# Keeping a graph convolution's attention scores in PSUM from relu to the attention's products, and writing the mask to PSUM

**Profiler page.** The page is one execution under the profiler, slowest core; times in us unless marked ns, Lnnn a source line. Parts: engine busy times, 40 slices in busy tenths (PEclk is TensorE's granted clock), DMA queues, the critical chain, the costliest instruction groups (busy, mean ns, idle before and its releaser), DMA issues.

```text
span 2039.1 us, 25479 instructions
## 1 busy us (share of the span) xinstructions
PE 1911.1 (94%) x8196; PEld 1544.1 (76%) x8196; DVE 1722.2 (84%) x2939; ACT 959.4 (47%) x1376; POOL 1561.3 (77%) x1316
## 2 busy tenths in 40 slices
PE   0949989999999999999999999999999999999997
PEld 0427867887788877887788877888778888888886
DVE  7796999999979999899989999799989787643333
ACT  0315544645455454545445554544546454444442
POOL 0105877888788888887888878888888888888886
PEclk9979999999999999999999999999999999999999
DMA  9847989799998999999998999999998889989996
GB/s 357 303 159 221 306 268 265 205 314 291 317 270 230 332 296 320 227 281 305 313 288 218 325 288 324 245 253 329 300 263 202 230 221 234 232 218 235 231 232 174
DMA packets 150082, 541.45 MB, mean 266 GB/s; under 512 B 17088, under 2 KB 17600, under 8 KB 149952
## 3 DMA queue, kind: packets, MB, share of 16 engines
q1 hardware_dynamic: 113088, 405.59, 57.3%
q0 software_dynamic: 36864, 134.23, 34.5%
HBM read 405.54 MB, written 134.22 MB: 265 GB/s over the span
## 4 chain that ended last, share of the span: by engine, by line
PE 57%; DVE 37%; issue 3%; DMA 2%; POOL 0%; ACT 0%; POOLq 0%; SPq 0%; DVEq 0%; ACTq 0%
PE ps_y L337 14%; PE ps_y L338 14%; PE ps_y L339 14%; DVE low L621 6%; DVE o_sb L685 6%; DVE y_lo L678 5%; DVE xs L568 5%; DVE rest L630 5%; PE ps_out L361 4%; PE ps_out L363 4%; PE ps_out L362 4%; DVE work L600 3%; DVE adj_lo L638 2%; DMA stage<-x_time_dram 2%; DVE prob L634 1%
## 5 line engine op out<-in xcount | busy, mean ns | idle before, releaser
L530 POOL TENSOR_TENSOR o_sb<-o_sb,x_nat 128x512 f32<-128x512 f32 x512 | 660.9, 1327 | 294.1 <-DVE o_sb L685 217.4
L337 PE MATMUL ps_y<-adj_hi,xt_hi 128*128 128x512 f32 x2048 | 804.6, 393 | 26.9 <-DVE adj_lo L638 26.9
L338 PE MATMUL ps_y<-adj_lo,xt_hi 128*128 128x512 f32 x2048 | 800.1, 391 | 0.0
L339 PE MATMUL ps_y<-adj_hi,xt_lo 128*128 128x512 f32 x2048 | 799.8, 391 | 0.0
L520 POOL TENSOR_TENSOR xt_lo<-xt_in,xt_hi 128x512 fp32r<-128x512 f32 x512 | 680.8, 1367 | 75.5 <-ACT xt_hi L473 75.5
L685 DVE TENSOR_TENSOR o_sb<-ps_out,emb_sb 128x512 f32<-128x512 f32 x512 | 330.6, 687 | 267.0 <-PE ps_out L363 266.8
L486 ACT CAST y_hi<-ps_y 128x512 fp32r<-128x512 f32 x512 | 292.5, 584 | 479.0 <-PE ps_y L339 478.6
L337 PEld LDWEIGHTS ps_y<-adj_hi,xt_hi 128*128 128x128 f32 x2048 | 387.1, 189 | 112.3 <-DVE adj_lo L638 30.2
L338 PEld LDWEIGHTS ps_y<-adj_lo,xt_hi 128*128 128x128 f32 x2048 | 386.9, 189 | 81.6 <-issue 1.4
L339 PEld LDWEIGHTS ps_y<-adj_hi,xt_lo 128*128 128x128 f32 x2048 | 386.3, 189 | 81.0
L678 DVE TENSOR_TENSOR y_lo<-ps_y,y_hi 128x512 fp32r<-128x512 f32 x512 | 328.0, 683 | 7.6 <-ACT y_hi L486 7.6
(11 more groups left out here) (89 smaller groups left out, 1116.8 us busy)
## 6 DMA issues: line engine op xcount, KB each, us to landing
xt_in<-xt_dram SPq DMA_DIRECT2D x256, 512.0 KB, 4.7
x_nat<-x_dram POOLq DMA_DIRECT2D x256, 512.0 KB, 7.9
out_dram<-o_sb SPq DMA_DIRECT2D x256, 512.0 KB, 5.1
stage<-x_time_dram SPq DMA_DIRECT2D x224, 512.0 KB, 8.2
stage<-x_dram SPq DMA_DIRECT2D x32, 512.0 KB, 4.4
cw_sb<-cw_dram SPq DMA_DIRECT2D x1, 1024.0 KB, 8.1
cwa_sb<-cwa_dram SPq DMA_DIRECT2D x1, 1024.0 KB, 10.3
memT_sb<-mem_t_dram SPq DMA_DIRECT2D x1, 256.0 KB, 5.6
```

The source lines that it names most:

```text
L337: nc.tensor.matmul(o, xt_hi[:, g % XS, s, i, :], hi, start=i == 0, stop=False)
L338: nc.tensor.matmul(o, xt_hi[:, g % XS, s, i, :], lo, start=False, stop=False)
L339: last = nc.tensor.matmul(o, xt_lo[:, g % XS, s, i, :], hi, start=False, stop=i == NT - 1)
L530: nc.gpsimd.tensor_tensor(o_sb[:, g % OB, s, :], o_sb[:, g % OB, s, :], x_nat[:, g % XN, s, :], ALU.add).then_inc(row_done, 1)
```

**Old kernel.**

| what | value |
|---|---|
| median of 3 runs | 2041.31 us (2040.6 to 2046.1) |
| profiled execution, its own time | 2040.88 us |
| its span in the trace | 2039.1 us |
| PE (TensorE) busy | 1911.1 us, 94% |
| DVE (VectorE) busy | 1722.2 us, 84% |
| POOL (GpSimd) busy | 1561.3 us, 77% |
| ACT (ScalarE) busy | 959.4 us, 47% |
| chain that ended last | PE 57%, DVE 37%, issue 3%, DMA 2% |

**Reference program.**

```python
# B, C, N, T = 8, 128, 512, 64, all float32
xw = einsum('bcnt,dc->bdnt', x, W_w) + W_b
x_in = transpose(xw, (0, 3, 2, 1))
h = x_in.sum(axis=1)
e = h @ a_vec[:c] + transpose(h @ a_vec[c:], (0, 2, 1))
adj1 = softmax(relu(einsum('btnc,mc->bnm', x_in, memory) * scale), axis=-1)
adj2 = softmax(relu(einsum('bnc,bmc->bnm', h, h) * scale), axis=-1)
adj_f = stack([adj1, adj2], axis=-1) @ fc_w[0] + fc_b[0]
adj_w = softmax(e * cw + adj_f * cwa, axis=-1)
_, idx = top_k(adj_w, int(n * 0.8))
adj = adj_w * mask                       # mask is 1 at idx
xh = einsum('bcnt,bnm->bcmt', xw, adj)
xh = einsum('bcnt,cd->bdnt', xh, theta)
out = einsum('bcnt,dc->bdnt', xh, conv_w) + conv_b
return out * emb + x
```

**Patch.** The relu writes back to the PSUM banks that hold the scores, and the maximum reads them there. The first exponential stays in PSUM, the second goes to `work`. The attention's multiply-add reads and writes the first part in PSUM, and its product with `cwa` goes to `work`. The masked tile is written to a bank of `ps_adj`, where ScalarE takes the high part and VectorE the low part. TensorE waits for the attention (`attn_ready`) and the low parts (`alo_ready`) where it waited for the relu before it writes to those banks again. Batch 0 uses a second pair of banks for its odd tiles. The tables move some units.

```diff
--- before.py
+++ after.py
@@ -35,34 +35,41 @@
 MARK = -2.0
 
 
-MAKE = [49, 52, 10, 16]
-SEARCH = [0, 0, 30, 30]
-SPREAD = [30, 30, 30, 30]
+MAKE = [49, 55, 10, 16]
+SEARCH = [3, 3, 31, 31]
+SPREAD = [28, 28, 29, 29]
 MASK = [31, 32, 60, 61]
 
-MAKE_1 = [5, 8, 22, 26]
-SEARCH_1 = [20, 20, 38, 38]
-SPREAD_1 = [18, 18, 20, 20]
-MASK_1 = [38, 39, 59, 60]
+MAKE_0 = [49, 52, 10, 16]
+SEARCH_0 = [0, 0, 30, 30]
+SPREAD_0 = [30, 30, 30, 30]
+
+MAKE_1 = [4, 10, 22, 28]
+SEARCH_1 = [22, 22, 40, 40]
+SPREAD_1 = [16, 16, 19, 19]
+MASK_1 = [38, 39, 60, 61]
 PROJECT_H, PROJECT_WH = 45, 47
 PROJECT_WH_0 = 50
 
 
+def make_at(a, i):
+    if a == 1:
+        return MAKE_1[i]
+    return (a - (2 if i < 2 else 1)) * UNITS + (MAKE_0 if a == 0 else MAKE)[i]
+
+
 def making(b, u, offset):
-
-    tiles = [(b + 2, i) for i in (0, 1) if b + 2 != 1 and MAKE[i] + offset == u]
-    if b + 1 == 1:
-        tiles += [(1, i) for i in range(NT) if MAKE_1[i] + offset == u]
-    else:
-        tiles += [(b + 1, i) for i in (2, 3) if MAKE[i] + offset == u]
-    return [(a, i) for a, i in tiles if 0 <= a < B]
+    return [(a, i) for a in range(b, b + 3) for i in range(NT)
+            if 0 <= a < B and make_at(a, i) + offset == b * UNITS + u]
 
 
 def searching(b, u):
-    start, spread = (SEARCH_1, SPREAD_1) if b + 1 == 1 else (SEARCH, SPREAD)
-    if not 0 <= b + 1 < B:
+    a = b + 1
+    if not 0 <= a < B:
         return []
-    return [(b + 1, i, n) for i in range(NT) for n in range(ROUNDS) if start[i] + n * spread[i] // ROUNDS == u]
+    start = SEARCH_0 if a == 0 else SEARCH_1 if a == 1 else SEARCH
+    spread = SPREAD_0 if a == 0 else SPREAD_1 if a == 1 else SPREAD
+    return [(a, i, n) for i in range(NT) for n in range(ROUNDS) if start[i] + n * spread[i] // ROUNDS == u]
 
 
 def masking(b, u, offset):
@@ -197,6 +204,12 @@
         def wh_banks(r):
             return ps_y[1] if r == 0 else ps_adj
 
+        def score_banks(a, i):
+            return ps_y[0] if a == 0 and i % 2 == 1 else ps_adj
+
+        def masked_bank(i):
+            return ps_adj[:, (0, 1, 1, 0)[i], :]
+
         def sums_done(r):
 
             return CHUNKS * (r + 1 if r == 0 else r)
@@ -274,7 +287,9 @@
 
             def project_h(r):
                 pe.wait_ge(summed, sums_done(r))
-                pe.wait_ge(relu_done, r * NT)
+                if r > 0:
+                    pe.wait_ge(attn_ready, r * NT)
+                    pe.wait_ge(alo_ready, (r - 1) * NT + 2)
                 nc.tensor.matmul(ps_adj[:, 0, :], wT_sb[:, :], xs[:, :], start=True, stop=True).then_inc(h_ps, 1)
 
             def fold_time(j):
@@ -286,6 +301,9 @@
 
             def project_wh(r):
                 pe.wait_ge(h_sb, r + 1)
+                if r == 1:
+                    pe.wait_ge(attn_ready, NT)
+                    pe.wait_ge(alo_ready, 2)
                 banks = wh_banks(r)
                 nc.tensor.matmul(banks[:, 1, :], a_sb[:, 1:2].to_broadcast([P, P]), hT[:, :], start=True, stop=True)
                 for i in range(NT):
@@ -300,15 +318,18 @@
                 if a > 0 and i == 0:
                     pe.wait_ge(erow_ready, a + 1)
                     pe.wait_ge(wh1_ready, a + 1)
-                if i > 0:
-                    pe.wait_ge(relu_done, a * NT + i)
+                if a == 0 and i >= 2:
+                    pe.wait_ge(attn_ready, i - 1)
+                if a > 0:
+                    pe.wait_ge(attn_ready, a * NT + i)
                 if a > 0 and i == (0 if a == 1 else 2):
                     pe.wait_ge(bias_ready, a)
                 tile = slice(i * P, (i + 1) * P)
                 for k, other in enumerate((mem_split, h_split)):
-                    nc.tensor.matmul(ps_adj[:, k, :], h_split[:, 0, tile], other[:, 0, :], start=True, stop=False)
-                    nc.tensor.matmul(ps_adj[:, k, :], h_split[:, 0, tile], other[:, 1, :], start=False, stop=False)
-                    last = nc.tensor.matmul(ps_adj[:, k, :], h_split[:, 1, tile], other[:, 0, :], start=False, stop=True)
+                    o = score_banks(a, i)[:, k, :]
+                    nc.tensor.matmul(o, h_split[:, 0, tile], other[:, 0, :], start=True, stop=False)
+                    nc.tensor.matmul(o, h_split[:, 0, tile], other[:, 1, :], start=False, stop=False)
+                    last = nc.tensor.matmul(o, h_split[:, 1, tile], other[:, 0, :], start=False, stop=True)
                 last.then_inc(s_done, 1)
 
             def side(b, u):
@@ -341,10 +362,10 @@
 
             def sum_bias(b):
                 if b == 0:
-                    pe.wait_ge(relu_done, NT)
+                    pe.wait_ge(exp_done, NT)
                     pe.wait_ge(erow_ready, 2)
                 else:
-                    pe.wait_ge(relu_done, (b + 1) * NT + 2 if b + 1 < B else B * NT)
+                    pe.wait_ge(exp_done, (b + 1) * NT + 2 if b + 1 < B else B * NT)
                 for i in range(NT):
                     hi, lo = adj_hi[:, b % 2, i, :], adj_lo[:, b % 2, i, :]
                     nc.tensor.matmul(ps_adj[:, 1, :], pb_split[:, 0, :], hi, start=i == 0, stop=False)
@@ -415,15 +436,16 @@
 
             def relu(a, i):
                 act.wait_ge(s_done, a * NT + i + 1)
+                banks = score_banks(a, i)[:, :, :].rearrange("p s m -> p (s m)")
+                nc.scalar.activation(banks, banks, ACT.Relu, scale=SCALE).then_inc(relu_done, 1)
+
+            def exps(a, i):
+                act.wait_ge(sneg_ready, a * NT + i + 1)
+                banks = score_banks(a, i)
                 if i >= WB:
                     act.wait_ge(logit_sum, a * NT + i - WB + 1)
-                nc.scalar.activation(work[:, i % WB, :, :].rearrange("p s m -> p (s m)"), ps_adj[:, :, :].rearrange("p s m -> p (s m)"), ACT.Relu, scale=SCALE).then_inc(relu_done, 1)
-
-            def exps(a, i):
-                act.wait_ge(sneg_ready, a * NT + i + 1)
-                w = work[:, i % WB, :, :]
-                nc.scalar.activation(w[:, 0, :], w[:, 0, :], ACT.Exp, bias=sneg[:, i, 0:1], accum_out=ssum[:, i, 0:1])
-                nc.scalar.activation(w[:, 1, :], w[:, 1, :], ACT.Exp, bias=sneg[:, i, 1:2], accum_out=ssum[:, i, 1:2]).then_inc(exp_done, 1)
+                nc.scalar.activation(banks[:, 0, :], banks[:, 0, :], ACT.Exp, bias=sneg[:, i, 0:1], accum_out=ssum[:, i, 0:1])
+                nc.scalar.activation(work[:, i % WB, 1, :], banks[:, 1, :], ACT.Exp, bias=sneg[:, i, 1:2], accum_out=ssum[:, i, 1:2]).then_inc(exp_done, 1)
 
             def scale_second(a, i):
                 act.wait_ge(coef_ready, a * NT + i + 1)
@@ -442,7 +464,7 @@
                 if a >= 2:
                     act.wait_ge(node_done, 2 * PAIRS * (a - 1))
                 act.wait_ge(masked, a * NT + i + 1)
-                nc.scalar.copy(adj_hi[:, a % 2, i, :], prob[:, i, :]).then_inc(ahi_ready, 1)
+                nc.scalar.copy(adj_hi[:, a % 2, i, :], masked_bank(i)).then_inc(ahi_ready, 1)
 
             def side(b, u):
                 for a, i in making(b, u, 1):
@@ -577,7 +599,7 @@
 
             def score_max(a, i):
                 dve.wait_ge(relu_done, a * NT + i + 1)
-                V.tensor_reduce(sneg[:, i, :], work[:, i % WB, :, :], AX.X, ALU.max, negate=True).then_inc(sneg_ready, 1)
+                V.tensor_reduce(sneg[:, i, :], score_banks(a, i)[:, :, :], AX.X, ALU.max, negate=True).then_inc(sneg_ready, 1)
 
             def coefficients(a, i):
                 dve.wait_ge(exp_done, a * NT + i + 1)
@@ -594,11 +616,11 @@
                 step(V.scalar_tensor_tensor(prob[:, i, :], e_row[:, :], wh1[:, i:i + 1], cw_sb[:, i, :], ALU.add, ALU.mult))
 
             def attention(a, i):
-                w0, w1 = work[:, i % WB, 0, :], work[:, i % WB, 1, :]
+                first, second = score_banks(a, i)[:, 0, :], work[:, i % WB, 1, :]
                 dve.wait_ge(second_ready, a * NT + i + 1)
                 dve.wait_ge(coef_ready, a * NT + i + 1)
-                after(step(V.scalar_tensor_tensor(w0, w0, coef[:, i, 0:1], w1, ALU.mult, ALU.add)))
-                V.tensor_tensor(w0, w0, cwa_sb[:, i, :], ALU.mult).then_inc(attn_ready, 1)
+                after(step(V.scalar_tensor_tensor(first, first, coef[:, i, 0:1], second, ALU.mult, ALU.add)))
+                V.tensor_tensor(work[:, i % WB, 0, :], first, cwa_sb[:, i, :], ALU.mult).then_inc(attn_ready, 1)
 
             def row_max(a, i):
                 dve.wait_ge(logit_sum, a * NT + i + 1)
@@ -630,12 +652,15 @@
                 replaced[a, i, n] = step(V.match_replace(rest[:, i, :], low8[:, i, :], values, MARK))
 
             def apply_mask(a, i):
+                dve.wait_ge(attn_ready, (a + 1) * NT + i - 1 if i >= 2 and 2 <= a + 1 < B else (a + 1) * NT)
                 after(replaced[a, i, ROUNDS - 1])
-                V.scalar_tensor_tensor(prob[:, i, :], rest[:, i, :], MARK, prob[:, i, :], ALU.is_gt, ALU.mult).then_inc(masked, 1)
+                if a == 0 and i == 2:
+                    dve.wait_ge(erow_ready, 2)
```

(3 more changed lines are left out.)

**Outcome.** Change in run time: -0.5%.

The changed kernel took 2031.76 us (median; 2028.8 to 2033.8) against 2040.88 us: a ratio of 0.995, 95% interval 0.9939 to 0.9961. It is faster by 9 us, where 25 us were forecast. The profiled execution took 2033.82 us, with a span of 2032.0 us.

The account below looks back on a forecast made before the run. TensorE and VectorE were taken to share the bound where the change acts. Regaining 33 us in five stretches and about 12 in the saturated one, minus 20 of new waits, gave 25 us: 2016 us, range 1994 to 2040.

Parts of the forecast that it names:

- 25 us were forecast: Whole kernel: 33 us regained in five stretches, about 12 in the saturated one, minus 20 of new waits; faster by over 0.3% 0.74.
- 45 us as regained: TensorE time won back from the relieved VectorE: 33 us in five stretches plus about 12 in the saturated one.
- Operations with a PSUM source take about 0.7 us: Attention's multiply-add (2.5 us) and the mask's low part (2.25 us) fall to about 0.7 us each, some 13 us a batch.
- All of the gain belongs to the move into PSUM: Whole kernel: the forecast sum holds only regained VectorE crowding and new waits, with no term for moved unit tables.
- 33 us can be regained in the five middle stretches: Stretches with the next batch's time sums: crowded VectorE costs TensorE some 6.6 us in each of five, about 33 us.
- some 14 us of new waits there: Middle batches' part of the new waits of scores for the previous tile's attention, forecast at some 3 us a batch.
- 12 us can be regained in the stretch where VectorE was saturated: Between 230 and 350 us, VectorE busy 119.7 of 120 us: about 12 us more regained.
- New waits of 20 us over seven batches: Scores wait for the previous tile's attention where both fall into one unit, twice a batch: some 3 us a batch.
- the place that was worked out: Scores after the mix ending at 931.64 us: TensorE arrives near 934.6, attention ends near 938.4 or 936; wait 1 to 4 us.
- The second place: The other place in each batch where scores and the previous tile's attention share a unit: a smaller wait than 1 to 4 us.

**Why the prediction had the sign right and the size wrong.**

The main cause of the small gain: the VectorE time that the change frees is real, but the PSUM banks that free it are the ones that the next tile's scores need, and TensorE now waits for the attention where it had waited at the mix. Between 350 and 1550 us it lost 18.5 us of old waits and got 12.3 us of new ones, with 3.4 us more at half clock behind two of them. With one tile's scores moved two units earlier and nothing else changed, those waits went and the kernel took 2014.8 us against 2031.8. The same shift with scores and mask in SBUF took 2034.1 us, so it was the wait that cost, not the place.

TensorE's losses to VectorE in those 1200 us of each profiled execution follow the times, out of order only for runs within 3 us of each other. "At the mix" is the wait until VectorE has emptied the bank that the channel mix writes, "low part" and "attention" are waits for those results, and "half clock" is what the matmuls lost where the granted clock fell below 1.00 (an estimate: one minus the clock, summed over windows of 2 us). The kernel before took 2039.0 to 2040.9 us beside the other runs.

| kernel | at the mix | low part | attention | half clock | sum, us | time, us |
|---|---|---|---|---|---|---|
| only the scores in PSUM, changed unit tables | 10.4 | 0 | 12.4 | 8.5 | 31.3 | 2043.7 |
| before | 21.9 | 1.8 | 0 | 5.2 | 28.9 | 2040.9 |
| the change | 5.2 | 0 | 12.3 | 3.4 | 20.9 | 2031.8 |
| all in SBUF, changed tables, third tile's scores two units earlier | 19.7 | 0.5 | 0 | 0 | 20.2 | 2034.1 |
| all in SBUF, changed tables | 17.7 | 0.5 | 0 | 1.7 | 19.9 | 2031.6 |
| only the mask in PSUM, old tables | 13.4 | 0 | 0 | 5.1 | 18.5 | 2028.2 |
| the change, third tile's scores two units earlier | 3.3 | 0 | 2.3 | 0 | 5.6 | 2014.8 |

Two steps of the prediction failed. It counted 45 us as regained from the faster VectorE, 12 of them in a stretch that gave nothing back; and it put the moved unit tables at nothing, though by themselves they gave a ratio of 0.9956, beside the 0.995 of the whole change. Step by step:

- **Operations with a PSUM source take about 0.7 us: right.** The attention's multiply-add took 751 ns, the low part 680 ns. The mask still read two SBUF tiles and stayed at 1363 ns, as said. VectorE's busy time fell from 1722.2 to 1634.7 us.
- **All of the gain belongs to the move into PSUM: wrong, and not considered.** The changed tables alone, with every tile still in SBUF, took VectorE to 1682.3 us and the kernel to 2031.6 us, the time of the whole change. So the sign was right partly by luck. With those tables, moving the scores cost 12 us (2043.7) and moving the mask as well won them back (2031.8). The two reliefs overlap and cannot be split into shares: with the old tables and only the mask in PSUM the low part fell to 680 ns all the same, and the kernel took 2028.2 us. The whole move with the old tables was not run. By the order of the lists it would come to a standstill (argued, not run): the old tables start the second tile's scores three units after the first's, while the attention that they would wait for comes six units after.
- **33 us can be regained in the five middle stretches, against some 14 us of new waits there (five of the seven batches' 20): both somewhat off.** Matmuls issued in those 1200 us went from 5143 to 5186, and 43 x 0.227 us is 9.8 us, where 19 were forecast. With the new waits and their half clock added back (12.3 and 3.4), the regained part is about 25.5 us, an estimate; with the third tile's scores two units earlier 5260 were issued, 26.6 us more than before. So the 33 was some 7 us too large. It was a difference in matmul counts between a stretch with time sums and one without, taken in full for time that this change would give back.
- **12 us can be regained in the stretch where VectorE was saturated: wrong, nothing was.** TensorE issued 450 matmuls there instead of 454, 0.9 us less, where the forecast had some 9 us more after the new wait. A wait of 8.9 us for the attention stood in place of waits at the mix (11.0 us before, 5.0 after). In the kernel of 2014.8 us, with the third tile's scores started two units earlier in this batch too, that wait fell to 1.2 us, but the waits at the mix rose from 4.9 to 11.9 us and the time was 2014.7 us. So here it was not the new wait that held TensorE: VectorE was still busy 113.4 of 120 us, and a wait that was removed came up at the next mix.
- **New waits of 20 us over seven batches: the sum right, in part by luck.** They came to 22.5 us in eight waits. Five of them, in the middle batches, are 2.5 us each at the place that was worked out: TensorE was there at 935.2 us and the attention ended at 937.6. The second place in the same batches, where less was expected, shows no wait, and the one of 8.9 us in the saturated stretch was not foreseen. The projection in the prologue that waits 6.1 us for the low parts, 2.0 us longer than before, was missed.
- **The forecast gain of 25 us against 9 us** is thus missed by some 9 us in the middle stretches and some 10 in the saturated one. In the two profiled executions, 7.1 us apart, the matmul counts close the account: 43 more in the middle, 4 fewer in the saturated stretch and 9 fewer before it (495 instead of 504) leave 30, or 6.8 us.

On the swelling: with the PSUM source the multiply-add lost it, while the mask, with a PSUM output and two SBUF sources, kept it. The Trainium skill, page "SBUF — State Buffer", section "Who interferes with whom", says that a VectorE instruction with two SBUF inputs contends with a GpSimd instruction that reads SBUF, and that one with at most one SBUF input, outside the modes that use both ports, does not. The trace agrees: in the changed kernel 27 of the 32 multiply-adds, now with one SBUF input, overlapped GpSimd operations, and none took over 0.76 us, while the mask with two took 0.68 to 4.82 us.

**What to carry to other kernels.**

Keeping data in PSUM freed VectorE here, but it also holds the bank longer: count the bank's new holder against the next writer in the order of the lists, and start the holder earlier by the length of that wait before the gain is judged. Where the crowded engine has no room left, as between 230 and 350 us here, that does not help: the wait moves to the next place. For what a crowded engine costs, read the waits that end on it and the granted clock behind them; a difference in counts between two stretches also holds everything else that differs. When a change also moves a schedule, run the schedule alone: here the changed tables with everything in SBUF took 2031.6 us, the time of the whole change.

**What the runs showed of the hardware that was not expected.**

A VectorE operation with two SBUF sources can lose to several GpSimd operations in a row. VectorE and then GpSimd around 855 us in the kernel before (start us, us, engine, line, what):

```profile
855.66 4.96 DVE L600 SCALAR_TENSOR_TENSOR work<-work,coef 128x512 f32<-128x512 f32 x1
860.66 0.69 DVE L601 TENSOR_TENSOR work<-work,cwa_sb 128x512 f32<-128x512 f32 x1
```

```profile
854.77 2.80 POOL L530 TENSOR_TENSOR o_sb<-o_sb,x_nat 128x512 f32<-128x512 f32 x2
857.27 2.80 POOL L520 TENSOR_TENSOR xt_lo<-xt_in,xt_hi 128x512 fp32r<-128x512 f32 x2
```

The multiply-add began inside the first of four GpSimd operations and ended 0.55 us after the last, at 4.96 us, where its shortest was 0.74 us. The next product, again with two SBUF sources and with GpSimd then at a DMA issue, took 0.69 us. All 32 multiply-adds of that kernel, sorted by the GpSimd operations that their records overlap, show the same steps: 0.74 to 0.76 us with none (11 of them), 1.51 to 2.75 us with one or two (14), 4.75 to 4.96 us with four (7). So the price depends on how many GpSimd operations follow each other at that moment. With the changed unit tables and everything in SBUF none met four and the longest took 1.81 us, which is how a shift of units took the mean from 2205 to 1437 ns.

Behind a wait the clock was lower for some us. In the changed kernel TensorE stood idle for 8.9 us until 269.84 us, and for 2.5 us until 703.26 us. Windows behind these two waits and after the first (length, busy us of PE, PEld, DVE, ACT and POOL with their instructions, granted clock, DMA share, GB/s):

```profile
269.84:272.50 2.66, 2.66 (x6) 2.15 (x7) 2.66 (x5) 0.00 (x0) 1.47 (x2) 0.50 1.08 371
276.00:286.00 10.00, 10.00 (x46) 8.29 (x45) 9.20 (x17) 5.52 (x12) 5.86 (x5) 1.00 0.46 144
704.00:706.00 2.00, 2.00 (x6) 1.53 (x5) 1.46 (x2) 0.18 (x1) 2.00 (x3) 0.50 1.04 274
```

The granted clock was 0.50, the level of 1.2 GHz, for the scores behind the wait of 8.9 us, six matmuls in 2.66 us, and 1.00 again later. Over the whole stretch from 230 to 350 us this is no loss against the kernel before, whose mean clock there was 0.94 as well. Of the five waits of 2.5 us, two were followed by such a stretch (at 704 and 1404 us) and three were not; no run here shows what decides it.
